# A hundred unread matmuls at the front of TensorE's list, the set-up products in work banks, and a new merge of the streams

**Profile.** One profiled execution on the slowest core, in us unless ns is written; L12 is line 12 of the kernel. 1 busy time (PEld: TensorE's weight loads), 2 busy tenths in 40 slices (PEclk: granted clock), 3 DMA queues, 4 the chain that ended last, 5 costly groups with the idle time before them and its releaser, 6 DMA issues.

```text
span 684.8 us, 11184 instructions
## 1 busy us (share of the span) xinstructions
PE 592.8 (87%) x3778; PEld 302.8 (44%) x3778; DVE 481.9 (70%) x1879; ACT 328.9 (48%) x474; POOL 167.8 (25%) x328
## 2 busy tenths in 40 slices
PE   3354577678998989989899989999999989999997
PEld 1121342144445444644445444554446435644553
DVE  3579835677698779976798769987898679531321
ACT  1101133438634864267533863458534862497442
POOL 4010022235302430133302430054204420233200
PEclk9865566599999999999999999999999999999999
DMA  6451140002500350005300170005400340000000
GB/s 214 123 137 47 53 122 1 1 7 63 154 1 6 101 147 1 1 7 154 92 2 7 37 198 13 1 6 155 94 0 7 111 121 1 7 17 1 1 15 15
DMA packets 29744, 38.45 MB, mean 56 GB/s; under 512 B 3412, under 2 KB 25048, under 8 KB 29400
## 3 DMA queue, kind: packets, MB, share of 16 engines
q1 hardware_dynamic: 29688, 37.74, 19.8%
HBM read 22.66 MB, written 15.60 MB: 56 GB/s over the span
## 4 chain that ended last, share of the span: by engine, by line
PE 43%; DVE 6%; issue 2%; ACT 2%; DVEq 0%; ACTq 0%
PE accum_y L780 12%; PE accum L766 5%; PE work L611 3%; PE score L743 3%; PE work L598 3%; PE score L754 3%; PE work L613 3%; PE work L603 3%; PE work L612 3%; DVE junk L929 2%; PE work L620 2%; PE work L658 1%; ACT pT L505 1%; PE accum_y L778 1%; PE work L641 1%
## 5 line engine op out<-in xcount | busy, mean ns | idle before, releaser
L929 DVE CUSTOM_DVE_ANT_0 junk<-score,mask_q 128x384 bf16<-128x384 f32 (+3 forms) x512 | 216.8, 486 | 42.2 <-PE score L743 41.3
L505 ACT ACTIVATE pT<-score 128x1024 f32<-128x1024 f32 (+1 forms) x192 | 160.9, 881 | 62.2 <-PE score L754 61.1
L456 POOL TENSOR_SCALAR_AFFINE_SELECT pT<-pT 128x256 f32<-128x256 f32 x256 | 103.5, 425 | 260.5 <-ACT pT L505 259.8
L573 ACT ACTIVATE hid<-work,b 128x512 f32<-128x512 f32 x128 | 88.0, 689 | 129.9 <-PE work L613 128.5
L780 PE MATMUL accum_y<-hid,w 128*128 128x512 f32 x256 | 136.5, 616 | 0.1
L743 PE MATMUL score<-ks,qs 64*128 64x384 bf16 (+3 forms) x512 | 61.5, 327 | 28.6 <-DVE row_max L929 14.6
L611 PE MATMUL work<-xe,w 128*128 128x512 f32 x128 | 80.9, 632 | 0.3 <-DVE res L1016 0.2
L766 PE MATMUL accum<-pT,v 128*32 128x512 f32 (+3 forms) x1024 | 80.7, 459 | 0.0
L754 PE MATMUL score<-qs,ks 64*128 64x512 bf16 (+3 forms) x512 | 60.2, 308 | 13.6 <-ACT pT L505 8.3
L446 POOL TENSOR_TENSOR powout<-powin,half_pow 128x4 f32<-128x4 f32 (+1 forms) x24 | 29.5, 1228 | 137.5 <-DVE powin L875 92.4
L743 PEld LDWEIGHTS score<-ks,qs 64*128 64x128 bf16 x512 | 18.7, 96 | 81.5 <-issue 36.1
(11 more groups left out here) (145 smaller groups left out, 727.3 us busy)
## 6 DMA issues: line engine op xcount, KB each, us to landing
qs<-q_stack_d SPq DMA_DIRECT2D x32, 256.0 KB, 4.4
ks<-k_stack_d SPq DMA_DIRECT2D x32, 256.0 KB, 5.2
q_stack_d<-parts SPq DMA_DIRECT2D x8, 384.0 KB, 2.6
k_stack_d<-parts SPq DMA_DIRECT2D x8, 384.0 KB, 2.8
q_stack_d<-parts SPq DMA_DIRECT2D x8, 256.0 KB, 2.9
k_stack_d<-parts SPq DMA_DIRECT2D x8, 256.0 KB, 3.1
x_item<-in_x SPq DMA_DIRECT2D x4, 256.0 KB, 7.4
w<-in_W2T SPq DMA_DIRECT2D x1, 1024.0 KB
```

Source lines behind the costliest of these rows:

```text
L456: ins = pool.affine_select(out=tile, in_=tile, compare_op=ALU.is_ge, fill=0.0, base=0, pattern=[[0, 2], [1, P]], channel_multiplier=-1)
L505: nc.scalar.activation(pT[:, g % 2, half:half + 2, first:last], SC[i][:, :, 0:last - first], ACT.Exp, scale=SCALE).then_inc(sc_free[i].sem, 1)
L573: nc.scalar.activation(hid[:, c % 4, :], W[i][:, :], ACT.Relu, bias=b1[:, c:c + 1])\
L929: ins = V_.tensor_tensor_reduce(junk[:, i, spare:spare + cols], SC[i][:, j, to:to + cols], mask_q[:, T - cols:T], 1.0, -3e38, ALU.add, ALU ...
```

**Starting point.**

| what | us |
|---|---|
| median of 3 runs | 690.87 (690.38 to 694.11) |
| the profiled execution's own time | 686.81 |
| its span, first to last instruction | 684.8 |
| TensorE matmuls busy | 592.8 (87%) |
| VectorE busy | 481.9 (70%) |
| ScalarE busy | 328.9 (48%) |

**Task.**

```python
def ffn(x):
    x = x + mla_attention(rmsnorm(x, norm1_w))      # causal, 16 heads, rope, keys and values by way of 64 latents
    x = x + moe(rmsnorm(x, norm2_w))                # top 1 of 4 experts, 128 -> 512 -> 128, relu
    return x

x = x + 0.5 * ffn(layernorm(x))
u = layernorm(x)
sim = (u @ u.T) / maximum(norm_i * norm_j, 1e-8)
x = x + softmax(sim) @ u + u
x = x + 0.5 * ffn(layernorm(x))
```

**Patch.** A seventh stream, w, of 100 matmuls (identity times the mask, 512 columns, bf16) is put into TensorE's list; they write into the experts' accumulator, which nobody reads until the first expert products overwrite it. All of them stand ahead of the first item's experts: 41 in one row between the first item's last key product and the second item's front, 89 in all ahead of the first scores of item 0. The two set-up products go into work banks with the ordinary turn of those banks, in place of the accumulators, so that the waits on the set-up at the first weighted sum go. MERGE is new over its whole length, not just where w stands; as many other events stand ahead of 0 and of 1 as before.

```diff
+N_WARM = 100
...
 MERGE = """
-ff0ffffffffffffffmmffmsmmfmmmmmfmffmmmmmmmmmmfmf1sssssssmmpsmsspmmspsmsmsmmpspmssmpssmmssmsmsmmpsmpm
-mmpppmpfccssffssfcsssffsscfsscffpccpssffsspscfpseeseecsseesfspceemspemmeeemmppmmeecsspemmpmmeeemmemp
-epmmeeemmeemcemmeecfmeesfeccfssffseesscsfsseffpccsspfscsfspffsecppssffeesseepssfffmmeesefmmpmeppsmff
...
+wwwwwwfwfwwww0fwfffwwwwwwfwwwwwwwwwwwwwffwwwwffwwwwwwwwwwwwwwwwwwwwwwwwwwwwwwwwwwwwwwwwwfffffmmmmmww
+ffmmwwwwwfmmmmmmmmmmmwfsfmmmfwwwwmwff1sssssfswsmsswsmmmppsmssmspwsssmmpsssmmppmppsswmsmmmmmmwpwwsmmp
+pmmpwccsssscwswcffssfssfsfssffsfpcwssffpsspfppsscccsspfscesspmmeemeemmeecsemmeppemmeeemmppmmeceemeem
...
 def schedule():
     rest = {name: iter([e for item in range(N_ITEM) for e in events_of(name, item)]) for name in STREAMS}
-    setup = {"0": ("setup", 0, 0), "1": ("setup", 1, 0)}
+    rest["w"] = iter([("warm", n, 0) for n in range(N_WARM)])
+    setup = {"0": ("work", "LATENT_W", 0), "1": ("work", "OWN", 0)}
     out = [setup[x] if x in setup else next(rest[x]) for x in "".join(MERGE.split())]
...
                 elif what == "turn_y":
                     act.wait_ge(*y_full.at(item, 1))
+                    act.wait_ge(*read_out(0, "OWN"))
                     nc.scalar.activation(yT[:, :], A[1][:, :], ACT.Identity, bias=idle_neg[:, 0:1]).then_inc(y_free.sem, 1)
...
-            def setup_latent():
-
-                pe.wait_ge(setup_dve, 1)
-                pe.matmul(A[1][:, 0:2 * P], lat_affine[:, :], wukv_raw[:, :], start=True, stop=True)\
-                  .then_inc(setup_pe, 1)
-
-            def setup_experts():
-
-                pe.wait_ge(setup_dve, 3)
+            def setup_latent(bank):
+                return pe.matmul(bank[:, 0:2 * P], lat_affine[:, :], wukv_raw[:, :], start=True, stop=True)
+
+            def setup_experts(bank):
                 for c in range(NCH):
-                    pe.matmul(A[1][:, 0:1], w2[:, c, :], relu_b1[:, c:c + 1], start=(c == 0), stop=(c == NCH - 1))
+                    pe.matmul(bank[:, 0:1], w2[:, c, :], relu_b1[:, c:c + 1], start=(c == 0), stop=(c == NCH - 1))
                 for c in range(NCH):
-                    last = pe.matmul(A[0][0:NE, 0:D], relu_b1_by_e[:, c, :], w2[:, c, :],
+                    last = pe.matmul(bank[0:NE, P:P + D], relu_b1_by_e[:, c, :], w2[:, c, :],
                                      start=(c == 0), stop=(c == NCH - 1))
-                last.then_inc(setup_pe, 1)
+                return last
 
...
+                if name == "LATENT_W":
+                    pe.wait_ge(setup_dve, 1)
+                    return setup_latent
+                if name == "OWN":
+                    pe.wait_ge(setup_dve, 3)
+                    return setup_experts
...
                 pe.wait_ge(*sum_free.at(item, g))
-                if item == g == 0:
-                    pe.wait_ge(setup_dve, 4)
...
                 if c == 0:
                     pe.wait_ge(*y_free.at(item, 0))
                     if item == 0:
-                        pe.wait_ge(setup_dve, 4)
+                        pe.wait_ge(*read_out(0, "OWN"))
...
+            def warm(n):
+
+                if n == 0:
+                    pe.wait_ge(setup_pool, 2)
+                pe.matmul(A[1][:, :], ident_b[:, :], mask_q[:, :], start=True, stop=True)
+
             for what, k, item in SCHEDULE:
-                if what == "work":
+                if what == "warm":
+                    warm(k)
+                elif what == "work":
                     emit = stage(item, k)
                     i, use = WORK_AT[what, k, item]
                     pe.wait_ge(*w_free[i].at(0, use - 1))
                     emit(W[i]).then_inc(w_full[i].sem, 1)
-                elif what == "setup":
-                    (setup_latent, setup_experts)[k]()
...
-                dve.wait_ge(setup_pe, 1)
-                V_.tensor_copy(wk[:, 0, :], A[1][:, 0:P])
-                V_.tensor_copy(wv[:, :], A[1][:, P:2 * P]).then_inc(setup_steps, 1)
-                dve.wait_ge(setup_steps, 1)
+                bank = bank_of(0, "LATENT_W")
+                dve.wait_ge(*filled(0, "LATENT_W"))
+                V_.tensor_copy(wk[:, 0, :], W[bank][:, 0:P])
+                V_.tensor_copy(wv[:, :], W[bank][:, P:2 * P]).then_inc(w_free[bank].sem, 1)
+                dve.wait_ge(*read_out(0, "LATENT_W"))
...
-                dve.wait_ge(setup_pe, 2)
-                V_.tensor_scalar(idle_neg[:, :], A[1][:, 0:1], -1.0, None, ALU.mult)
-                V_.tensor_tensor(own_bias[:, :], A[0][0:NE, 0:D], b2[:, :], ALU.add).then_inc(setup_dve, 1)
+                bank = bank_of(0, "OWN")
+                dve.wait_ge(*filled(0, "OWN"))
+                V_.tensor_scalar(idle_neg[:, :], W[bank][:, 0:1], -1.0, None, ALU.mult)
+                V_.tensor_tensor(own_bias[:, :], W[bank][0:NE, P:P + D], b2[:, :], ALU.add).then_inc(w_free[bank].sem, 1)
 
```

More of the change, by code:

```diff
@@ L117 @@
 MERGE = """
-ff0ffffffffffffffmmffmsmmfmmmmmfmffmmmmmmmmmmfmf1sssssssmmpsmsspmmspsmsmsmmpspmssmpssmmssmsmsmmpsmpm
-mmpppmpfccssffssfcsssffsscfsscffpccpssffsspscfpseeseecsseesfspceemspemmeeemmppmmeecsspemmpmmeeemmemp
-epmmeeemmeemcemmeecfmeesfeccfssffseesscsfsseffpccsspfscsfspffsecppssffeesseepssfffmmeesefmmpmeppsmff
[L121 to L127, removed]
+wwwwwwfwfwwww0fwfffwwwwwwfwwwwwwwwwwwwwffwwwwffwwwwwwwwwwwwwwwwwwwwwwwwwwwwwwwwwwwwwwwwwfffffmmmmmww
+ffmmwwwwwfmmmmmmmmmmmwfsfmmmfwwwwmwff1sssssfswsmsswsmmmppsmssmspwsssmmpsssmmppmppsswmsmmmmmmwpwwsmmp
+pmmpwccsssscwswcffssfssfsfssffsfpcwssffpsspfppsscccsspfscesspmmeemeemmeecsemmeppemmeeemmppmmeceemeem
+mepmmeeecmmsmeeemcceeeefeefcsfscssfecessfcssefcssffsspfpfppffffesecssesseessffffseecsmepmeepmmppmmee
+mmfsemmeefmmefepsmffsffmmfcppmmesmpfmmceememcfceeeefcesseeeffccsesscffseseessffscpffessffpefsppsfsee
+sfseeessccemmeefpeemmffeemecssfssffffmmppmffpsfffmmppmmppeemmeecmmfmmfmeemmeeeemeefcfeeeesfssccffses
+eessfessfscfpfccssffspcsspfppfeesseecsfessfeceffssfpmfsppsmffmmeeempfsfmmfppmsmmeemfffmeecmmffeemepf
+mmceeemcmmeecmeeeeemcffcceeceffseseessfesscfsscpffessffeffffeesseeeepsseecesseffsmpfmmfpssffsfmffsff
+fmmepepmmcppsmfsmpemmfsemmppmmepemmcscmmemeeeemeeecceeefffessffsssfsssfsspfsfcssfpfsspeefccsspecsses
+eessceesmememcsempmeeepmmppmmeepmmppmmepsmmeecemmeememmeceeemmeceeeeeccssccsessecseeccsspsseessepees
+seecesspessppssepessppssepeeecpeppeeceeecceeeeeeceeceeeccceeeeeceeeeceeeeeeeeeeeeeeceeeeeeeeeeeeee
 """
@@ L265, in program @@
         late_loads = sem("late_loads")
-        setup_pe = sem("setup_pe")
         setup_dve = sem("setup_dve")
@@ L833, in setup_experts @@
                 V_.tensor_scalar(relu_b1[:, :], b1[:, :], 0.0, None, ALU.max).then_inc(setup_steps, 1)
-                dve.wait_ge(setup_steps, 2)
+                dve.wait_ge(setup_steps, 1)
                 for e in range(NE):
@@ L840, in setup_experts @@
                 V_.tensor_scalar(w1_raw, w1_raw, n2w[:, 0:1], None, ALU.mult).then_inc(setup_steps, 1)
-                dve.wait_ge(setup_steps, 3)
+                dve.wait_ge(setup_steps, 2)
                 V_.tensor_tensor(w1_high.bitcast(I32), w1_raw.bitcast(I32), high_bits[:, 0:1].to_broadcast([P, NE * HID]),
                                  ALU.bitwise_and).then_inc(setup_steps, 1)
-                dve.wait_ge(setup_steps, 4)
+                dve.wait_ge(setup_steps, 3)
                 V_.tensor_copy(w1[:, 0, :].bitcast(F32R), w1_high)
                 V_.tensor_tensor(w1[:, 1, :].bitcast(F32R), w1_raw, w1_high, ALU.subtract)
-                dve.wait_ge(setup_pe, 2)
-                V_.tensor_scalar(idle_neg[:, :], A[1][:, 0:1], -1.0, None, ALU.mult)
-                V_.tensor_tensor(own_bias[:, :], A[0][0:NE, 0:D], b2[:, :], ALU.add).then_inc(setup_dve, 1)
+                bank = bank_of(0, "OWN")
+                dve.wait_ge(*filled(0, "OWN"))
+                V_.tensor_scalar(idle_neg[:, :], W[bank][:, 0:1], -1.0, None, ALU.mult)
+                V_.tensor_tensor(own_bias[:, :], W[bank][0:NE, P:P + D], b2[:, :], ALU.add).then_inc(w_free[bank].sem, 1)
             def moments(src):
@@ L1069, in run @@
             def run(what, k, item):
-                if what == "setup":
-                    (setup_latent, setup_experts)[k]()
+                if k == "LATENT_W":
+                    setup_latent()
+                elif k == "OWN":
+                    setup_experts()
                 elif what == "mid_moments":
```

**Estimate beforehand.** No one engine was taken to bound the first 140 us, TensorE's own work the rest; gains of 4 + 7 + 2 less 2 us cost made 11 us, giving 680 us, between 669 and 689.

**Effect.** The kernel now needs 0.73% more time.

The changed kernel is slower: 697.55 us median (690.01 to 703.60, 20 runs) against 691.04 us (686.33 to 694.65, 20 runs) for the kernel before; the ratio is 1.0073, 95% interval 1.0047 to 1.0100. The medians are over all runs, but every ratio here is taken over fast runs alone (of the changed kernel 16 of 20; a run counts as slow from 1.5% above the fastest of its kernel), so a ratio is not the quotient of the two medians. The profiled execution of the changed kernel has a span of 696.8 us.

A forecast was written before the change was run, and what follows sets the result against it.

The forecast's parts named there:

- the last term of the sum: Set-up products in a work bank and the new order behind 140 us: counted as zero, within 4 us either way.
- 11 us for what the unread matmuls give: Net gain in the first 140 us if unread matmuls hold the 2.4 GHz level: 4 + 7 + 2 - 2.
- A faster set-up product, 4 us: Experts' set-up products, at half clock and ending 13.2 us after they begin, get shorter: 4 us gained.
- The weighted sums with the scores between them, 7 us: First item's three slow weighted sums go from 4.49 us towards 2.36 at full clock; with scores between, 7 us gained.
- The row maxima, 2 us: Row-maximum stretch: VectorE busy 9.13 of 10 us at clock 0.50, so faster TensorE gives only some 2 us.
- The unread matmuls' own cost, 2 us: The hundred unread matmuls take at most some 60 us, mostly in TensorE's idle time; 2 us charged against the gain.
- The prediction's way to a slower kernel: Clock falls again in row maxima, 20 unread matmuls delay ready scores, new order loses some: about 700 us; slower, chance 0.08.

**Why the prediction was wrong.**

The prediction was 680 us (669 to 689), faster; measured were 697.55 us, slower by 0.7%.

**The step that failed** is the last term of the sum. It said that the products in a work bank and the new order behind 140 us count as zero, within 4 us either way. The products in a work bank are zero: moved alone, they gave a ratio to the kernel before of 0.9997. The new order is not, and it is the main cause of the outcome. With the same 100 unread matmuls, the kernel took 0.9883 of the time before when only the first 110 events stood in the new order, 0.9983 with 200, 1.0046 with 420, and 1.0073 with all 998: 1.9%, or 13 us, for the order behind event 110 alone. With the old order for the first 110 events and the new one behind, it was 1.0051; with the old order everywhere 0.9880 (681.2 us). Without any unread matmul the new order took 709.7 us and the old one 690.0.

The only reason given was that TensorE is busy for 94% of the time behind 140 us, so that the rest is bound by its own work and a gain at the front merely moves it forward. But that work has no fixed length: the waits of TensorE and its clock both change with the order, as the stretches below show.

**What the order changes.** Nothing is added to the work; TensorE, which sets the pace behind 140 us, gets through the same events more slowly. Windows between the ends of its 110th, 200th, 420th and 840th event and the end (stretch, length, busy us and instructions of TensorE, its weight loads, VectorE, ScalarE and GpSimd, clock, DMA share, GB/s), first of the changed kernel:

```profile
145.50:205.70 60.20, 52.93 (x367) 24.98 (x366) 44.51 (x166) 32.81 (x47) 19.57 (x37) 0.91 0.23 63
205.70:340.50 134.80, 125.69 (x784) 65.15 (x782) 103.42 (x393) 74.12 (x108) 38.59 (x70) 0.97 0.24 65
340.50:588.70 248.20, 236.15 (x1601) 122.68 (x1598) 202.77 (x804) 132.57 (x194) 65.33 (x122) 0.99 0.19 52
588.70:696.80 108.10, 102.14 (x560) 55.45 (x558) 38.40 (x125) 55.25 (x80) 20.56 (x38) 0.99 0.03 9
```

then of the kernel with the same unread matmuls in the old order:

```profile
143.50:197.80 54.30, 49.16 (x365) 23.95 (x365) 42.34 (x161) 32.84 (x47) 19.82 (x38) 1.00 0.25 70
197.80:326.40 128.60, 119.96 (x787) 63.33 (x785) 103.55 (x399) 73.08 (x107) 37.45 (x69) 1.00 0.25 68
326.40:570.70 244.30, 235.35 (x1600) 120.99 (x1600) 205.94 (x809) 133.22 (x195) 65.87 (x123) 0.99 0.19 53
570.70:678.10 107.40, 101.80 (x560) 56.00 (x559) 36.38 (x121) 55.70 (x80) 20.29 (x38) 1.00 0.03 9
```

The lengths differ by 5.9, 6.2, 3.9 and 0.7 us, 16.7 in all. TensorE is idle (length less busy) for 34.4 us in the first and 28.3 in the second, which is 6.1 of them; the other 10.6 are longer busy time, and the clock column says why in part: 0.91 and 0.97 against 1.00 and 1.00 in the first two stretches, where TensorE has few gaps and a product at half speed makes the stretch longer.

Some waits of TensorE behind event 110 that differ, in the changed kernel (engine, line, what ended the wait: us in total, times, longest):

```profile
PE score L759 <- ACT pT L508: 4.5, 10, 1.0
PE score L748 <- DVE row_max L940: 2.7, 8, 0.7
...
PE work L626 <- DVE nmax_parts L953: 1.9, 3, 0.9
PE work L597 <- DVE n L875: 1.9, 2, 1.5
```

and in the kernel with the old order:

```profile
PE score L759 <- ACT pT L508: 3.9, 6, 1.0
...
PE work L597 <- DVE n L875: 0.8, 2, 0.4
...
PE score L748 <- DVE row_max L940: 0.4, 1, 0.4
```

In these two executions the new order brings TensorE to row maxima and their results when VectorE is not yet done with them.

What the falls of the clock weigh can be estimated from the stretches behind event 110 in which the clock stood at its lower level, first of the changed kernel (a further 2.2 us come after TensorE's last product), then of the one in the old order:

```profile
151.88:162.12 10.24, 9.37 (x36) 4.46 (x36) 4.43 (x20) 6.67 (x10) 5.09 (x12) 0.50 0.00 0
332.79:339.62 6.83, 6.27 (x16) 3.42 (x16) 3.54 (x20) 1.81 (x3) 1.01 (x1) 0.50 0.56 124
568.31:571.72 3.41, 3.41 (x7) 1.16 (x7) 2.44 (x11) 0.00 (x0) 0.00 (x0) 0.50 0.78 185
```

```profile
402.49:405.90 3.41, 3.41 (x10) 1.24 (x8) 2.71 (x15) 1.17 (x2) 0.00 (x0) 0.50 0.49 106
```

TensorE worked at the lower level for 19.1 us against 3.4. By the two lengths of a weighted sum, 4.49 us at the lower level and 2.36 at full clock, the 15.6 us more would have been some 8 us at full clock: an estimate of 7 of the 10.6 us. Other profiled executions fit. With the new order behind event 110 (the changed kernel, the same with the old order up to there, and the same without unread matmuls) the lower level lasted 22.0 to 26.0 us there, and the stretch took 550.6 to 553.5 us. With the old order (the kernel before, the set-up moved alone, 76 or 100 unread matmuls, and the new order up to event 110) it lasted 3.4 to 9.3 us, and the stretch took 534.6 to 539.4 us.

Neither the falls nor the waits are the whole of it. With the old order for events 110 to 200 and the new one elsewhere, the lower level lasted only 6.8 us behind event 110, and the stretch still took 544.3 us. With unread matmuls put into the waits between 141 and 157 us the clock there stayed at 1.00 instead of 0.59 and that stretch was 3.2 us shorter, but the kernel did not become faster (1.0123). And the new order is not all that makes the clock fall there: with 71 more unread matmuls ahead of event 110 the old order, too, had 22.4 us at the lower level behind it, and took 547.6 us. Why the clock falls for longer in the new order stays open, and so does how the loss divides between clock and waits. The mean clock of a whole run does not show it: runs at 0.944 to 0.946 took 696.0 to 698.6 us in the new order (five runs) and 682.4 to 686.1 us in the old one (three runs). The place of a fall tells more. In the profiled executions of the changed kernel and of the one with the old order behind event 110 the lower level lasted 77.2 and 77.6 us in all, but 22.6 and 9.3 us behind that event; they took 696.8 and 686.4 us.

**The other terms.** The prediction counted 11 us for what the unread matmuls give, and the sum was about right: 1.2% or 8 us in the old order (ratio 0.9997 without them, 0.9880 with), 2.1% or 15 us in the new one (1.0284 without, 1.0073 with). That was luck, for its parts were not right:

- A faster set-up product, 4 us: did not come. It still lasted 13.3 us at half clock, after a wait of 4.99 us that the few unread matmuls ahead of it did not fill. With 16 more put into that wait and the row maxima filled too, it lasted 8.9 us, and the kernel was no faster for it (0.9903 against 0.9880).
- The weighted sums with the scores between them, 7 us: did not come. Three of the first item's four sums were slow before (3.58, 4.49 and 4.20 us, the last 2.36); the 4.49 us lay wholly at the lower level (110.6 to 120.8 us), not at a mixed clock as the prediction has it. In the changed kernel only the first was slow (4.49 us), but from the moment when VectorE takes up the set-up to the end of the last sum it took 49.3 us, as against 49.0. In another kernel with the same first 110 events three of the sums were slow again (4.37, 4.44 and 3.24 us).
- The row maxima, 2 us: did not come, and could hardly: with the clock held at 0.95 there, VectorE stayed busy for 32.6 of 35 us.
- The unread matmuls' own cost, 2 us: they kept TensorE busy for 28.2 us in all, about half of the 60 that the prediction allowed at most; what they push back was not measured apart.

What came instead lay in the first 40 us, for which the prediction counted nothing: the second item's front started 4.5 us sooner, and the first 76 unread matmuls alone gave a ratio of 0.991 in the old order.

The prediction's way to a slower kernel had three clauses. That the clock falls again in the row maxima was right (0.66 from 38 to 63 us). That the new order loses was right, but it was given no price of its own. That unread matmuls hold up ready scores did not decide it: with all 100 taken away the new order was slower still (1.0284).

**What to carry to other kernels.**

A new order of the whole program is a change of its own, and counts for no less than the idea it is delivered with: keep the old order, add the idea, and measure the two apart before believing either. Where two orders have done the same events at some point, they can be joined there, and a few such joints show in which stretch an order loses, though the parts need not add up. Unread matmuls in TensorE's waits paid where TensorE's latency is in the chain and nothing else fills the wait (here the first 40 us); where VectorE bounds the stretch, holding the clock gave next to nothing.

**What the runs showed of the hardware.**

The clock column said 1.00 for the kernel before between 10 and 20 us, and the products there ran at half speed all the same: a query product took 2.02 us, and 1.08 us in the changed kernel at the same printed clock. The kernel before has no clock record ahead of 21.8 us, and a stretch without a record is printed as full. The products' own lengths tell the level better: TensorE had done nothing in the first 10 us. The Trainium skill, in "TensorE: Matmul & The Clock Gate", Part 1, under "What's actually happening", says of it that "the default state is throttled, and activity releases the throttle"; the two lengths agree with that.

The clock also fell without a long wait: in the changed kernel it was at its lower level, 1.2 GHz, from 131.4 to 138.2 us, after a stretch from 115 us on in which no wait of TensorE was longer than 0.94 us.

How long the clock stands at its lower level changes from one execution to the next with the same instructions. Five kernels have the same first 110 events and the same unread matmuls among them; in their profiled executions these took 143.8 and 145.5 us with the lower level granted for 54.6 us, and 148.8, 149.2 and 149.4 us with 68.3. Over whole runs the same is seen: in 20 runs of the changed kernel the fastest, 690.0 us, had a mean clock of 0.960 and the slowest, 703.6 us, one of 0.931.
